# Moving the output products of an attention loop to other steps, and one reduction ahead of another on VectorE

**Profiler page.** The page is one execution under the profiler, slowest core; times in us unless marked ns, Lnnn a source line. Parts: engine busy times, 40 slices in busy tenths (PEclk is TensorE's granted clock), DMA queues, the critical chain, the costliest instruction groups (busy, mean ns, idle before and its releaser), DMA issues. The chain is left out here.

```text
span 4130.0 us, 71752 instructions
## 1 busy us (share of the span) xinstructions
PE 3454.0 (84%) x21254; PEld 2971.4 (72%) x21255; DVE 2672.9 (65%) x5924; ACT 1723.4 (42%) x3893; POOL 1499.8 (36%) x2695
## 2 busy tenths in 40 slices
PE   2698998888989889889889889833279999999998
PEld 1587887777878778778778778722167777777777
DVE  3676777777777777778777767766334444445566
ACT  3454554555555445445445445421133333332111
POOL 1322222222222222222223222126556556651554
PEclk8899999999999999999999999965589999999999
DMA  7200000211101110110120010059254454542665
GB/s 293 83 30 31 34 25 36 85 35 37 35 25 37 65 55 24 37 35 24 39 77 34 24 37 34 11 171 97 36 185 168 162 199 165 185 152 87 206 203 161
DMA packets 119830, 357.25 MB, mean 87 GB/s; under 512 B 16960, under 2 KB 17344, under 8 KB 114272
## 3 DMA queue, kind: packets, MB, share of 16 engines
q1 hardware_dynamic: 60064, 208.42, 16.6%
q0 software_dynamic: 31808, 94.60, 7.2%
q10 hardware_dynamic: 27648, 50.34, 3.2%
HBM read 258.34 MB, written 94.96 MB: 86 GB/s over the span
## 5 line engine op out<-in xcount | busy, mean ns | idle before, releaser
L593 ACT ACTIVATE at_probs<-at_slot,at_shift 128x128 f32<-128x128 f32 (+7 forms) x512 | 381.3, 745 | 618.6 <-DVE at_shift L664 616.9
L43 PE MATMUL at_sum_ps<-at_pT_hi,at_lat_hi 128*128 128x256 f32 (+1 forms) x1280 | 372.0, 291 | 118.3 <-DVE at_acc L641 118.3
L606 DVE TENSOR_TENSOR at_pT_lo<-at_turn,at_pT_hi 128x512 fp32r<-128x512 f32 (+3 forms) x768 | 402.5, 550 | 88.8 <-ACT at_pT_hi L536 83.9
L739 PE MATMUL at_turn<-at_ident,at_probs 128*128 128x128 f32 x2304 | 367.2, 282 | 62.0 <-DVE at_probs L631 25.6
L512 POOL TENSOR_TENSOR at_sums_eps<-at_sums,at_att_eps 128x4 f32<-128x4 f32 x256 | 53.5, 209 | 972.9 <-DVE at_sums L706 972.9
L521 POOL TENSOR_TENSOR at_turned<-at_qk,at_cos 128x128 f32<-128x128 f32 x256 | 119.1, 465 | 771.2 <-DVE at_qk L681 771.2
L606 DVE TENSOR_TENSOR at_oT_lo<-at_sum_ps,at_oT_hi 128x256 fp32r<-128x256 f32 x256 | 108.6, 424 | 447.9 <-ACT at_oT_hi L536 447.9
L664 DVE TENSOR_REDUCE at_shift<-at_slot 128x1 f32<-128x128 f32 (+7 forms) x512 | 384.1, 750 | 0.3 <-PE at_slot L764 0.3
L44 PE MATMUL at_sum_ps<-at_pT_lo,at_lat_hi 128*128 128x256 f32 (+1 forms) x1280 | 381.7, 298 | 0.0
L536 ACT ACTIVATE at_pT_hi<-at_turn 128x512 fp32r<-128x512 f32 (+3 forms) x768 | 349.7, 489 | 72.0 <-PE at_turn L739 63.2
L45 PE MATMUL at_sum_ps<-at_pT_hi,at_lat_lo 128*128 128x256 f32 (+1 forms) x1280 | 379.6, 297 | 0.0
(11 more groups left out here) (269 smaller groups left out, 10384.5 us busy)
## 6 DMA issues: line engine op xcount, KB each, us to landing
ex_w_raw<-in_w SPq DMA_DIRECT2D x32, 1536.0 KB, 7.9
scratch_y<-ex_y ACTq DMA_DIRECT2D x160, 256.0 KB
at_wqk_hi<-scratch_w_hi SPq DMA_DIRECT2D x32, 640.0 KB, 3.9
at_wqk_lo<-scratch_w_lo SPq DMA_DIRECT2D x32, 640.0 KB, 5.1
at_wvo_hi<-scratch_w_hi SPq DMA_DIRECT2D x32, 512.0 KB, 3.6
at_wvo_lo<-scratch_w_lo SPq DMA_DIRECT2D x32, 512.0 KB, 4.5
pw_raw<-in_attn_w SPq DMA_DIRECT2D x8, 1280.0 KB, 7.9
at_x_in<-in_x SPq DMA_DIRECT2D x17, 512.0 KB, 3.6
```

What stands on the lines that cost most here:

```text
L43: pe.matmul(out, a, b, start=start, stop=False)
L593: nc.scalar.activation(probs[:, s % 2, 0:width], slot[:, s % 2, 0:width], ACT.Exp, bias=shift[:, s % 2:s % 2 + 1], accum_out=row_sum[:, s ...
L606: return nc.vector.tensor_tensor(dst, src, high, ALU.subtract).then_inc(signal, 1)
L739: last = nc.tensor.transpose(turn[:, w % 2, k - blocks[0], :], probs[:, s % 2, k * P:(k + 1) * P], ident[:])
```

**Timings so far.**

| | before |
|---|---|
| time, median of 3 runs | 4138.6 us (4124.33 to 4140.3) |
| time of the profiled execution | 4131.58 us |
| its span | 4130.0 us |
| TensorE matmul busy (PE) | 3454.0 us, 84% |
| VectorE busy (DVE) | 2672.9 us, 65% |
| ScalarE busy (ACT) | 1723.4 us, 42% |
| GpSimd busy (POOL) | 1499.8 us, 36% |

**Task.**

```python
q = (x @ wq).reshape(b, s, H, DK)
q = _rmsnorm(q, q_norm_w).transpose(0, 2, 1, 3)
latent = x @ w_kv_down
v = (latent @ wv).reshape(b, s, H, DK).transpose(0, 2, 1, 3)
...
k = _rmsnorm(k, k_norm_w)
scores = jnp.einsum('bhqd,bhkd->bhqk', q, k) * scale
...
attn = jax.nn.softmax(scores, axis=-1)
out = jnp.einsum('bhqk,bhkd->bhqd', attn, v)
out = out.transpose(0, 2, 1, 3).reshape(b, s, H * DK)
return out @ wo
```

**Change tried.** Three output products of a round get other steps: tile 3 goes from step 14 to 13, tile 4 from 15 to 14, tile 7 from 19 to 20 (which is step 4 of the next round), so that one more step closes the last round. Before, the outputs at steps 15 and 19 shared a step with values (step 15, and step 3 of the next round); now only the one at step 13 does. VectorE adds the output of such a shared step within that step, behind the row maxima; all others are added as before at the start of the next step. The sum of the squares moves, in VectorE's list of a step, from behind the low halves of q and k to a place ahead of the scaling of q and k and of those low halves.

```diff
@@ -162,13 +162,13 @@
 
 
     PV_AT = {4 * g + 2 * h + 3: (g, h) for g in range(TB // GQ) for h in range(2)}
-    OUT_AT = {8: 0, 10: 1, 12: 2, 14: 3, 15: 4, 16: 5, 18: 6, 19: 7}
+    OUT_AT = {8: 0, 10: 1, 12: 2, 13: 3, 14: 4, 16: 5, 18: 6, 20: 7}
     PROJECT = {"plain": [1, 3, 5, 7, 9, 11, 13, 14], "norm": [3, 5, 7, 8, 10, 11, 13, 14]}
     TURN = {"plain": [4, 6, 8, 10, 12, 14, 17, 18], "norm": [6, 8, 10, 11, 13, 14, 17, 18]}
     STATS_AT, XN_AT = {2: 1, 5: 2, 8: 3, 13: 4}, {3: 1, 6: 2, 9: 3, 14: 4}
     ROWS_AT = {0: 0, 1: 1, 4: 2, 5: 3, 7: 4, 8: 5, 10: 6, 11: 7}
     LATENT_AT, VALUE_AT = {2: 0, 6: 1, 9: 2, 12: 3}, {3: 0, 7: 1, 10: 2, 13: 3}
-    LAST_STEP = 20
+    LAST_STEP = 21
 
 
     def style(kind):
@@ -217,11 +217,13 @@
         return [(d,) + PV_AT[x] for d, x in owned(kind, u) if x in PV_AT]
 
 
-    def outputs_before(kind, u):
-
-        if u > 0:
-            return [(d, t, sum_at[kind]["out", d, t]) for d, t in outputs_at(kind, u - 1)]
-        return [(-1, OUT_AT[STEPS - 1], -2)] if follows(kind) else []
+    def added_at_once(kind, u):
+
+        return outputs_at(kind, u) if values_at(kind, u) else []
+
+    def added_after(kind, u):
+
+        return outputs_at(kind, u - 1) if u > 0 and not values_at(kind, u - 1) else []
 
     def values_before(kind, u):
 
@@ -631,14 +633,15 @@
                     nc.vector.tensor_scalar(probs[:, s % 2, 0:width], probs[:, s % 2, 0:width], row_inv[:, one],
                                             None, ALU.mult).then_inc(probs_ready, 1)
 
+                def add_output(d, t):
+                    if (kind == "first" or swaps) and d == 0 and t % GT == 0:
+                        dve.wait_ge(acc_loaded[t // GT], 16 * b + 16)
+                    dve.wait_ge(sum_filled, sum0 + sum_at[kind]["out", d, t] + 1)
+                    nc.vector.tensor_tensor(acc[:, t, :], sum_ps[:], acc[:, t, :], ALU.add).then_inc(sum_done, 1)
+
                 for u in range(steps_in(kind)):
-                    for d, t, place in outputs_before(kind, u):
-                        if (kind == "first" or swaps) and d == 0 and t == 0:
-                            dve.wait_ge(acc_loaded[0], 16 * b + 16)
-                        if d == -1 and t == GT:
-                            dve.wait_ge(acc_loaded[1], 16 * b if swaps or kind == "after" else 16 * b + 16)
-                        dve.wait_ge(sum_filled, sum0 + place + 1)
-                        nc.vector.tensor_tensor(acc[:, t, :], sum_ps[:], acc[:, t, :], ALU.add).then_inc(sum_done, 1)
+                    for d, t in added_after(kind, u):
+                        add_output(d, t)
                     for d, g, h, _ in values_before(kind, u):
                         dve.wait_ge(oT_hi_done, GROUPS * r + (GROUPS * d + 2 * g + h) + 1)
                         low(oT_lo[:, g % 2, h, :], sum_ps[:, 0:SPLIT], oT_hi[:, g % 2, h, :], sum_done)
@@ -671,6 +674,12 @@
                         wait_apart(dve, scratch, 1 + j % (TB // 2), ln_stats, 2 * n + 2)
                         for e in range(2):
                             nc.vector.bn_aggr(mean_var[:, e, :], stats[:, e, :]).then_inc(ln_aggr, 1)
+                    for d, t in added_at_once(kind, u):
+                        add_output(d, t)
+                    for i in projections(kind, u - 1) if u > 0 else []:
+                        n = TB * (r + 1) + i
+                        dve.wait_ge(squared, n + 1)
+                        nc.vector.tensor_reduce(sums[:, i, :], squares[:], AXIS_X, ALU.add).then_inc(summed, 1)
                     for d, i in projected_before(kind, u):
                         n = TB * (r + d) + i
                         dve.wait_ge(rstd_ready, n + 1)
@@ -700,10 +709,6 @@
                         dve.wait_ge(lat_hi_done, 2 * n + 1)
                         nc.vector.tensor_copy(lat_raw[:], qk_ps[:, 0:SPLIT])
                         low(latT_lo[:, cols], qk_ps[:, 0:SPLIT], latT_hi[:, cols], lat_lo_done)
-                    for i in projections(kind, u - 1) if u > 0 else []:
-                        n = TB * (r + 1) + i
-                        dve.wait_ge(squared, n + 1)
-                        nc.vector.tensor_reduce(sums[:, i, :], squares[:], AXIS_X, ALU.add).then_inc(summed, 1)
                     for j in pairs_at(kind, u, XN_AT):
                         n = (TB // 2) * bn + j
                         dve.wait_ge(ln_rstd_ready, n + 1)
```

**Outcome.** Change in run time: -2.5%.

| | before | after |
|---|---|---|
| median | 4132.15 us (4 runs, 4124.33 to 4140.3) | 4027.16 us (4 runs, 4023.79 to 4029.29) |
| ratio to before | 1 | 0.9745, 95% interval 0.972 to 0.977 |

What follows compares the result with a forecast made beforehand. TensorE was taken to set the pace in attention. Removing 4.06 us a round, 130 us over 32 rounds, less a fifth to a quarter, left about 100 us; less some 5 us for the sum, 4045 us, range 4005 to 4105.

Steps and rivals of the forecast that it cites:

- TensorE's wait for the adds to the one bank of outputs and values: In attention, TensorE's largest wait, for VectorE to empty the shared bank: 129.3 us in 54 waits, taken away by the change.
- the two waits of a round: At step 15 values wait 2.94 us behind the output's add; at steps 2 and 3 an output waits 1.12 us.
- the wait at steps 2 and 3: Two outputs follow one another, and the second waits 1.12 us a round for VectorE's add of the first.
- a fifth to a quarter would be lost to VectorE at step 0: TensorE reaches step 0's transposes before the probabilities are ready; a fifth to a quarter of 130 us lost, about 100 left.
- the moved sum of the squares would cost some 5 us: Low halves come later, so an 11.3 us wait grows; the 45.3 us rotated q/k wait may shrink; together some 5 us lost.

**Why the prediction was right, and where it was off.**

The prediction said 4045 us, from 4005 to 4105; the kernel took 4027 us.

- **That TensorE's wait for the adds to the one bank of outputs and values would go, and that this is the gain: right, and shown.** The main cause is that step 15 no longer has an output ahead of its values. With only the outputs of tiles 3 and 4 moved, so that step 15 is free, and all else as before but for step 13's add, which runs within its step, the kernel took 4028.6 us beside 4152.0 us for the kernel before on the same chip, ratio 0.971 (0.9689 to 0.9731). The wait for the adds fell by 111.0 us, and attention is 123.1 us shorter; the whole change brings 101.3 us there.
- **That the two waits of a round are 2.94 + 1.12 us, 130 us in 32 rounds: too small.** Ten rounds end where the code jumps back to a loop's start, and there the wait was 5.0 to 5.5 us, 23 us more in all than ten times 2.94. The wait for the adds fell by 144.6 us, from 153.9 to 9.3. The clock was missing from the sum as well: in one of the ten, behind 5.16 us of idling, TensorE's granted clock was 0.50, and most of the 24 matmuls of the values that followed ran at that level, so that they took 4.8 us (1031.02 to about 1035.82) where the round after took 2.8 us (1108.23 to the transposes at 1111.07). Over attention TensorE's busy time, for the same matmuls, fell by 32.1 us, and the time at half clock from about 150 to 89 us.
- **That the wait at steps 2 and 3 is worth its 1.12 us a round, 36 us: wrong.** With tile 7's output alone moved the kernel gained 0.14% (ratio 0.9986, 0.9974 to 0.9997), some 6 us: the wait for the adds fell by 32.6 us and that for the rotated q and k rose by 39.6 us. TensorE merely met the next thing that was late. On top of a freed step 15 the move brought 10 to 13 us.
- **That a fifth to a quarter would be lost to VectorE at step 0, where the probabilities are not ready, so that 100 us are left of the moved outputs: wrong in place and size.** The probabilities were ready in time (1077.26 against TensorE's 1077.91), and the wait for them fell from 25.6 to 6.1 us. With the outputs moved and the sum left at its old place, more than half of the wait was given back, at other places: 143.4 us of waits for the adds went, 41.8 us came back as waits for the rotated q and k and 35.2 us at the ends of the loop's passes, where TensorE now idles 3.7 to 4.1 us with no releaser shown. But its busy time fell by 49.5 us too, which was not in the sum, and attention became 136.5 us shorter. The ends of passes are in part an old cost in a new place: before, 23 us of it lay in the longer waits for the adds.
- **That the moved sum of the squares would cost some 5 us: right in mechanism, too small.** With the sum put back to its old place and the outputs left at their new ones the kernel took 3995.7 us, 31 us less than the changed kernel, and moved by itself the sum made the kernel before slower (ratio 1.0046, 1.0025 to 1.0067). The trade was seen as it is: the wait for k's low halves grew by 56.7 us, that for the rotated q and k is 42.7 us lower than without the move. Up to step 6 the sum, 0.67 us long, fills a gap on VectorE; from step 8 on there is hardly one, and it delays the release of a bank. In the round compared, the stretch from step 6 to 13 became 1.78 us longer.

So the total came near by luck in part. For the moved outputs the forecast was 100 us and they brought 136.5 in attention; for the moved sum it was a loss of 5 us, and the loss was 35.2 there. The change is two halves that pull against each other.

**What to carry to other kernels.**

When one accumulator bank serves two products, put them in steps that do not meet, and count a freed wait only up to the next late partner: freeing step 15 took 111.0 us of waits away and brought 123.1 us (32.0 us came back as waits at the ends of passes, and the matmuls took 37.4 us less), while 32.6 us of waits at steps 2 and 3 brought 6 us by themselves. On an engine with a fixed list, an operation moved ahead is free only in steps where that engine idled at that place; look at each step, not at the sum of idle time. When a change is made of two halves, time them apart.

**What the runs showed of the hardware.**

Where the code jumps back to a loop's start, TensorE idled 3.7 to 4.1 us in the changed kernel with no releaser shown, while bulk loads of weights ran as the pass ended, and 1.7 to 2.5 us with these loads cut to 64 columns; over attention such waits are 41.1 us and 25.1 us. They come at or shortly behind the ten places where it jumps back, and not where a loop's last pass ends. The Trainium skill, "Runtime: NRT & Kernel Launch", section "Instruction fetch mechanics", says that a taken branch to a target outside the pages held makes the engine fetch that page by DMA before it goes on; the trace agrees in place and in its dependence on other loads, but no run here shows the fetch itself as the cause. Before the change part of this price lay on VectorE: the add that TensorE waited for stood behind VectorE's own branch, and VectorE idled 2.13 us ahead of it with no releaser shown. TensorE itself, which came to its branch later and with the loads done, then idled 0.4 to 1.4 us at nine of the ten.

TensorE's granted clock goes between 1.00 and 0.50 within attention. It fell while TensorE waited at the end of a pass (idle from 1025.86 to 1031.02, the clock at 0.55 from 1028 to 1030), and stayed at 0.50 until after 1034, when the matmuls had long begun again, so this idle stretch cost more than its length. Not every one did: behind the 2.94 us of idling of the round after, the granted clock was 1.00 (from 1108 to 1111).
